# Transposing gathered token rows through memory and VectorE instead of TensorE, in a mixture-of-experts kernel

**Profiler page.** The page is one execution under the profiler, slowest core; times in us unless marked ns, Lnnn a source line. Parts: engine busy times, 40 slices in busy tenths (PEclk is TensorE's granted clock), DMA queues, the critical chain, the costliest instruction groups (busy, mean ns, idle before and its releaser), DMA issues.

```text
span 914.4 us, 19224 instructions
## 1 busy us (share of the span) xinstructions
PE 882.5 (97%) x4624; PEld 774.4 (85%) x4625; DVE 460.7 (50%) x943; ACT 399.2 (44%) x699; POOL 298.9 (33%) x374
## 2 busy tenths in 40 slices
PE   6899989999999999999999999999999999999993
PEld 4688868888888888888999999999999999999993
DVE  5776766447778755435424443344335444354221
ACT  4556453434333334424534544445345544445331
POOL 1000000000003777503344444444444454443442
PEclk9999999999999999999999999999999999999998
DMA  6722433322433354406647666676567666674442
GB/s 243 253 87 101 150 112 119 126 94 73 147 103 105 105 183 134 162 28 188 156 92 183 163 140 140 145 181 162 85 172 172 146 150 129 172 175 81 72 87 36
DMA packets 48355, 122.36 MB, mean 134 GB/s; under 512 B 8064, under 2 KB 8096, under 8 KB 48320
## 3 DMA queue, kind: packets, MB, share of 16 engines
q1 hardware_dynamic: 29440, 82.36, 26.9%
q0 software_dynamic: 18592, 39.04, 23.4%
q10 hardware_dynamic: 288, 0.52, 0.2%
HBM read 93.97 MB, written 27.94 MB: 133 GB/s over the span
## 4 chain that ended last, share of the span: by engine, by line
PE 94%; ACT 2%; DVE 2%; DMA 1%; issue 1%; POOL 0%; SPq 0%; ACTq 0%; POOLq 0%; DVEq 0%
PE ps_gu L1108 19%; PE ps_gu L1110 19%; PE ps_gu L1109 19%; PE ps_sy L1108 10%; PE ps_sy L1109 10%; PE ps_sy L1110 10%; PE ps_gu L1244 3%; PE ps_sy L1226 2%; PE ps_tr L1226 2%; DMA ctx_sb<-in_ctx_t 1%; PE ps_tr L1119 1%; DMA out_rows<-y_ring,scatter_row 1%; ACT hn_ring L398 0%; PE ps_tr L1128 0%; PE ps_tr L1127 0%
## 5 line engine op out<-in xcount | busy, mean ns | idle before, releaser
L1108 PE MATMUL ps_gu<-weights,ht_hi 128*128 x576 | 197.6, 343 | 0.6 <-DVE act_buf L1051 0.6
L1110 PE MATMUL ps_gu<-weights,ht_lo 128*128 x576 | 185.9, 323 | 0.0
L1109 PE MATMUL ps_gu<-weights,ht_hi 128*128 x576 | 185.6, 322 | 0.0
L1355 POOL DMA_INDIRECT out_rows<-y_ring,scatter_row x72 | 114.3, 1588 | 204.6 <-ACT y_ring L549 136.6
L1045 DVE TENSOR_TENSOR at_lo<-ps_gu,at_hi 128x384 fp32r<-128x384 f32 x72 | 40.1, 557 | 263.6 <-ACT at_hi L537 263.6
L1321 POOL DMA_INDIRECT slot_rows<-payload,slot_i x64 | 69.9, 1092 | 279.9 <-DVE slot_i L855 257.2
L1108 PE MATMUL ps_gu<-sht,wsh 128*128 128x512 f32 x352 | 139.2, 396 | 1.4 <-DVE sht L686 1.4
L1109 PE MATMUL ps_gu<-sht,wsh 128*128 128x512 f32 x352 | 138.4, 393 | 0.0
L1110 PE MATMUL ps_gu<-sht,wsh 128*128 128x512 f32 x352 | 138.3, 393 | 0.0
L549 ACT ACTIVATE y_ring<-ps_sy,scatter_row 128x512 f32<-128x512 f32 x72 | 49.6, 689 | 166.4 <-PE ps_sy L1110 105.4
L1108 PEld LDWEIGHTS ps_gu<-weights,ht_hi 128*128 128x128 f32 x576 | 108.7, 189 | 0.9 <-issue 0.9
(11 more groups left out here) (179 smaller groups left out, 1416.6 us busy)
## 6 DMA issues: line engine op xcount, KB each, us to landing
sh_stage<-in_sh SPq DMA_DIRECT2D x44, 768.0 KB, 4.3
stage<-in_gu SPq DMA_DIRECT2D x64, 352.0 KB, 4.8
stage<-in_dn SPq DMA_DIRECT2D x32, 256.0 KB, 4.7
h_rows<-hn_ring SPq DMA_DIRECT2D x16, 256.0 KB, 5.8
out_rows<-acc_first SPq DMA_DIRECT2D x12, 256.0 KB, 2.1
stage<-in_dn SPq DMA_DIRECT2D x16, 192.0 KB, 4.4
acc_first<-in_x SPq DMA_DIRECT2D x2, 1024.0 KB, 9.3
h_ring<-h_rows,gather_row POOLq DMA_INDIRECT x74, 3.6
```

The costliest lines, as they stand in the source:

```text
L1108: pe.matmul(dst, lhs_hi, rhs_hi, start=start, stop=False)
L1109: pe.matmul(dst, lhs_hi, rhs_lo, start=False, stop=False)
L1110: return pe.matmul(dst, lhs_lo, rhs_hi, start=False, stop=stop)
L1355: pool.indirect_dma_start(out, bass.IndirectOffsetOnAxis(ap=scatter_row[:, b, 0:1], axis=0), y_ring[:, b, :], None, bounds_check=TOKENS + ...
```

**Timings so far.**

| | before |
|---|---|
| median of 3 runs | 917.16 us (915.89 to 920.42) |
| profiled execution | 916.55 us, its span 914.4 us |
| PE busy | 882.5 us (97%) |
| PE weight load busy | 774.4 us (85%) |
| DVE busy | 460.7 us (50%) |
| ACT busy | 399.2 us (44%) |
| POOL busy | 298.9 us (33%) |
| HBM read, written | 93.97 MB, 27.94 MB |
| gathers (L1338) | 74, mean 1153 ns on POOL |
| scatters (L1355) | 72, mean 1588 ns on POOL |
| ht_lo (L1041) | mean 680 ns on DVE |
| transposes of h (L1226) | 292, 272 ns each, pipelined |
| chain that ended last | PE 94%, ACT 2%, DVE 2%, DMA 1% |

**Computes.**

```python
def _silu_mul(gu, inter):
    return jax.nn.silu(gu[:, :inter]) * gu[:, inter:]
...
x = hidden_states.reshape(-1, H)            # 2048 x 512
routing_probs = jax.nn.softmax((x @ gate_w.T).astype(jnp.float32), axis=-1)
topk_w, topk_idx = jax.lax.top_k(routing_probs, K)       # 4 of 16
topk_w = topk_w / topk_w.sum(axis=-1, keepdims=True)
combine = (jax.nn.one_hot(topk_idx, E, dtype=x.dtype) * topk_w[..., None]).sum(1)
shared = _silu_mul(x @ shared_gate_up.T, SI) @ shared_down.T     # SI = 1408
shared = shared * jax.nn.sigmoid(x @ shared_gate_vec.T)
def step(acc, ew):
    w_gu, w_d, cw = ew
    h = _silu_mul(x @ w_gu.T, I)                                 # I = 352
    return (acc + h @ w_d.T * cw[:, None], None)
...
x = x + _L0_ffn_ref(_layernorm(x, axis=-1), ...)
```

**Change tried.** GpSimd still gathers the rows of a tile, now into one of four buffers of `h_ring` and 24 tiles ahead (`AHEAD`): 24 gathers before the first tile, and one per step for the rest. SyncE stores each gathered tile to `sorted_rows` with its 512 columns cut in four quarters. ACT's queue loads it back so that a partition holds a quarter (128 columns) of four tokens, and VectorE transposes it in one instruction in squares of 32x32 into `ht_rows` in SBUF, two tiles ahead. ACT and VectorE split `ht_rows` as they split the PSUM bank before. The rows of the gate and up weights are reordered on the host to match. TensorE transposes no h any more. All 76 columns of the slot table are gathered, stored and loaded up to their use.

```diff
-SLOT_COLS = SLOT_TILES + 2
+SLOT_COLS = SLOT_TILES + 4
+AHEAD = 24
+ROWS = 4
+    sorted_dram = nc.dram_tensor("sorted_rows", [SLOT_COLS, KC, P, P], F32, kind="Internal").ap()
...
+        def expert_steps(eng, step, first_step=None):
...
+            if first_step:
+                for b, n in steps_of(eng, 0, SLOT_COLS - AHEAD, ROWS):
+                    first_step(n, b)
+                for b, n in steps_of(eng, SLOT_COLS - AHEAD + 2, SURE_TILES):
+                    step(n, b)
...
+            def store_sorted(n, q):                                    # SyncE
+                sp.wait_ge(gathered[q], (n // ROWS + 1) * 16)
+                at_least(sp, sorted_out[q % 2], n // 2 * 16)
+                dst = sorted_dram[bass.ds(n, 1), :, :, :].rearrange("o i q f -> q (o i) f")
+                sp.dma_start(dst, h_ring[:, q, :].rearrange("q (i f) -> q i f", i=KC)).then_inc(sorted_out[q % 2], 16)
...
             load_unit(walked(sp, NEXT_AT, SLOT_TILES + 1), 1)
+            for n in range(AHEAD // 2):
+                store_sorted(n, n % ROWS)
             for t in range(TILES - GROUP, TILES):
                 store_out(t)
+            for n in range(AHEAD // 2, AHEAD):
+                store_sorted(n, n % ROWS)
...
+            for q, n in steps_of(sp, 0, SLOT_COLS - AHEAD, ROWS):
+                next_unit(n)
+                store_sorted(n + AHEAD, q)
...
+            def load_quarters(n, b):                                   # ACT
+                at_least(act, eht_done, n - 1)
+                act.wait_ge(sorted_out[b], (n // 2 + 1) * 16)
+                src = sorted_dram[bass.ds(n, 1), :, :, :].rearrange("o i (r s) f -> (o i r) (s f)", s=KC)
+                act.dma_start(quarters[:, b, :], src).then_inc(quarters_in[b], 16)
             def ht_high(n, b):
                 act.wait_ge(eht_done, n + 1)
                 at_least(act, eup_done, n - 1)
-                nc.scalar.activation(ht_hi[:, b, :], ps_ht[b][:, :], ACT.Copy).then_inc(ehthi_done, 1)
+                nc.scalar.activation(ht_hi[:, b, :], ht_rows[:, b, :], ACT.Copy).then_inc(ehthi_done, 1)
...
             def step(n, b, split=None):                                # ACT
+                load_quarters(n + 3, (b + 1) % 2)
                 ht_high(n + 1, (b + 1) % 2)
...
+            def transpose_h(n, b):                                     # VectorE
+                dve.wait_ge(quarters_in[b], (n // 2 + 1) * 16)
+                at_least(dve, ehtlo_done, n - 1)
+                v.transpose(ht_rows[:, b, :].rearrange("p (m r s) -> p s m r", m=KC, s=KC),
+                            quarters[:, b, :].rearrange("p (s m f) -> p s m f", s=KC, m=KC)).then_inc(eht_done, 1)
...
                     at_low(n - 1)
                 ht_low(n + 1, (b + 1) % 2)
                 middle(n)
+                transpose_h(n + 2, b)
...
-            def transpose_h(n, b):                                     # TensorE
-                pe.wait_ge(gathered[b % 2], (n // 2 + 1) * 16)
-                at_least(pe, ehtlo_done, n - 1)
-                for k in range(KC):
-                    ins = pe.transpose(ps_ht[b % 2][:, k * P:(k + 1) * P], h_ring[:, b % 2, k * P:(k + 1) * P],
-                                       ident[:, :])
-                ins.then_inc(eht_done, 1)
...
-                transpose_h(n + 1, b + 1)
...
+            def gather_later(k, q):                                    # GpSimd
+                row = slot_tab[:, bass.ds(k + AHEAD, 1), 0:1]
+                g.tensor_copy(gather_row[:, q:q + 1], row.rearrange("p s o -> p (s o)")).then_inc(gather_row_ready, 1)
+                pool.wait_ge(gather_row_ready, k + 1)
+                alone(pool)
+                pool.wait_ge(sorted_out[q % 2], (k // 2 + (AHEAD // 2 - 1)) * 16)
+                alone(pool)
+                gather(q, gather_row[:, q:q + 1])
...
+            for n in range(AHEAD):
+                at_least(pool, sorted_out[n % 2], (n // 2 - 1) * 16)
+                gather(n % ROWS, slot_tab[:, n, 0:1])
+
+            def first_step(k, q):
+                gather_later(k, q)
+                expert_step(k + 2, q % 2)
             def expert_step(n, b):
-                gather(n + 2, b)
-                if not isinstance(n, int):
+                if not isinstance(n, int) or n > 1:
                     scatter(n - 2, b)
...
-        "in_gu": experts.transpose(0, 2, 1),
+        "in_gu": experts.transpose(0, 2, 1).reshape(E, KC, KC, P // KC, GU_W).transpose(0, 2, 1, 3, 4).reshape(E, H, GU_W),
```

More of the change, by code:

```diff
@@ L90, in build @@
         slot_tab = sb("slot_tab", [P, SLOT_COLS, 2], I32)
-        gather_row = sb("gather_row", [P, 2], I32)
+        gather_row = sb("gather_row", [P, ROWS], I32)
         scatter_row = sb("scatter_row", [P, 2, 2], I32)
@@ L154, in build @@
         sj = at("sj", 16384, [P, BLOCKS - 1, S], F32)
-        h_ring = at("h_ring", 0, [P, 2, H], F32)
-        ht_hi = at("ht_hi", 4096, [P, 2, H], F32R)
-        ht_lo = at("ht_lo", 8192, [P, 2, H], F32R)
+        h_ring = at("h_ring", 0, [P, ROWS, H], F32)
+        ht_hi = at("ht_hi", 8192, [P, 2, H], F32R)
         y_ring = at("y_ring", 12288, [P, 2, H], F32)
@@ L168, in build @@
         stage = at("stage", ht_at + HT_BYTES // HT_SLOTS, [P, NCH, GU_W], F32)
+        quarters_at = ht_at + HT_BYTES // HT_SLOTS + 4 * NCH * GU_W
+        quarters = at("quarters", quarters_at, [P, 2, H], F32)
+        ht_rows = at("ht_rows", quarters_at + 4096, [P, 2, H], F32)
+        ht_lo = at("ht_lo", quarters_at + 8192, [P, 2, H], F32R)
         rest_at = ht_at + HT_BYTES
@@ L182, in build @@
         ps_si = [*ps_gu, ps_tr]
-        ps_ht = [ps_tr, ps_sy[0]]
         ps_y = [ps_sy[1], ps_sy[2]]
@@ L194, in build @@
         pad_out = sem("pad_out")
-        gathered = [sem("gathered0"), sem("gathered1")]
+        gathered = [sem(f"gathered{q}") for q in range(ROWS)]
+        sorted_out = [sem("sorted_out0"), sem("sorted_out1")]
+        quarters_in = [sem("quarters_in0"), sem("quarters_in1")]
         sh_in = [sem(f"sh_in{q}") for q in range(RING)]
@@ L279, in load_x @@
                           ).then_inc(x_in[g], 16)
-        def expert_steps(eng, step):
+        def expert_steps(eng, step, first_step=None):
             step(0, 0)
@@ L286, in expert_steps @@
             more = walked(eng, MORE_AT, 0)
-            for b, n in steps_of(eng, 2, SURE_TILES):
-                step(n, b)
+            if first_step:
[3 more added lines that the diff above has]
+                    step(n, b)
+            else:
+                for b, n in steps_of(eng, 2, SURE_TILES):
+                    step(n, b)
             with eng.Fori(0, 2) as half:
@@ L368, in _, with next_unit @@
             load_unit(walked(sp, NEXT_AT, SLOT_TILES + 1), 1)
+            for n in range(AHEAD // 2):
+                store_sorted(n, n % ROWS)
             for t in range(TILES - GROUP, TILES):
                 store_out(t)
-            with sp.Fori(0, SLOT_TILES) as n:
+            for n in range(AHEAD // 2, AHEAD):
+                store_sorted(n, n % ROWS)
+            def next_unit(n):
                 with sp.If(walked(sp, LOAD_AT, n) > 0):
                     load_unit(walked(sp, NEXT_AT, n), walked(sp, UNIT_AT, n) + 2)
+            for q, n in steps_of(sp, 0, SLOT_COLS - AHEAD, ROWS):
+                next_unit(n)
+                store_sorted(n + AHEAD, q)
+            with sp.Fori(SLOT_COLS - AHEAD, SLOT_TILES) as n:
+                next_unit(n)
+            for q in sorted_out:
+                sp.wait_ge(q, SLOT_COLS // 2 * 16)
         @block.scalar
@@ L569, in _ @@
             act.wait_ge(walk_ready, 1)
+            for n in range(3):
+                load_quarters(n, n % 2)
             ht_high(0, 0)
@@ L590, in expert_step @@
                     step(n, b)
-            scaled_y(expert_steps(act, expert_step) - 1, 1)
+            tiles = expert_steps(act, expert_step)
+            scaled_y(tiles - 1, 1)
+            act.wait_ge(quarters_in[0], (tiles // 2 + 2) * 16)
+            alone(act)
         @block.vector
@@ L1036, in _ @@
                         keep_out(t)
+            def transpose_h(n, b):
[3 more added lines that the diff above has]
+                            quarters[:, b, :].rearrange("p (s m f) -> p s m f", s=KC, m=KC)).then_inc(eht_done, 1)
             def ht_low(n, b):
                 dve.wait_ge(ehthi_done, n + 1)
-                v.tensor_tensor(ht_lo[:, b, :], ps_ht[b][:, :], ht_hi[:, b, :], ALU.subtract).then_inc(ehtlo_done, 1)
+                v.tensor_tensor(ht_lo[:, b, :], ht_rows[:, b, :], ht_hi[:, b, :], ALU.subtract).then_inc(ehtlo_done, 1)
             def at_low(n):
@@ L1070, in _ @@
             dve.wait_ge(walk_ready, 1)
+            transpose_h(0, 0)
+            transpose_h(1, 1)
             ht_low(0, 0)
@@ L1256, in down @@
                 ins.then_inc(edown_done, 1)
-            pe.wait_ge(counts_kept, 1)
-            transpose_h(0, 0)
             shared_down(SLOTS - 1)
@@ L1329, in _, with gather @@
```

(22 more changed lines are left out.)

**Outcome.** Slower: a run takes 4.2% more time than it did.

The changed kernel takes 956.41 us (median of 4 runs, 953.29 to 958.86) against 918.62 us for the kernel before in the same runs: ratio 1.0418, 95% interval 1.0392 to 1.0445. It is about 38 us slower, where 900 us were forecast.

The account below looks back on a forecast made before the run. TensorE was taken to set the pace of the expert part. 917 - 31 (transposes) + 8 (slower scatters) + 5 (late first scatter) + 3 (first tile through memory) = 902 us; predicted 900 us, range 883 to 930 us.

Parts of the forecast that it names:

- That TensorE bounds the expert part, and that its transposes count in full: Expert part: TensorE, busy 140.00 of 140.00 us, sets the pace; dropping four transposes gives about 0.43 us per tile, 31 us.
- That 8 us would do for slower scatters: Expert part: added traffic slows scatter landings, some hold back ACT and then TensorE at a 6.3 us step; 8 us lost.
- the way to the other side: Full DMA engines, scatters landing after over 7 us set the step for 52 tiles: about 940 us; slower overall 0.21.
- That VectorE holds the transpose because it is 43% busy: Expert part: VectorE takes a 512-column transpose of estimated 0.7 us at 43% busy, save in steps that split weights.
- That the start costs 8 us: Kernel start: 24 gathers of 1.15 us delay the first scatter, 5 us; first tile's way through memory, 3 us.

**Why the prediction was wrong.**

**The main cause.** The change takes 0.35 us per tile from TensorE and hands the pace to two things that were just hidden behind it, and it starts the expert part late. The steps are read from at_low, which VectorE makes once per tile. 0.35 us is 6.76 less 6.41 us, the mean step of the last tiles, before and after. 21 us are lost at the start (the fifth at_low starts at 472.9 instead of 451.8 us). The 54 steps that follow have a mean of 7.14 us, where 6.70 - 0.35 = 6.35 us should have been: 43 us lost against 19 us won. The last 13 steps win 2 us. 21 + 43 - 19 - 2 is 43 us; the two profiled executions are 42 us apart in their spans, the medians 38 us.

Of the 43 us in the 54 steps nearly all lies in two steps per expert. The 12 steps that split gate/up weights take 7.85 us on average: 18 us above 6.35. The 12 ahead of them, in which the slow scatter is waited for, take 8.05 us: 20 us. The other 30 together lose 4 us. In the chain of work that ended last the scatters hold 24% of the span, where they held 1% before. Such a share is no price: with 12 gathers ahead instead of 24 it is 10% at nearly the same step (7.11 us), since two limits of nearly one size stand side by side. The largest part with a run to show it is the chain of scatters: with the stores and loads in full and VectorE's transpose moved ahead of the splits, cutting each scatter from 128 to 32 rows took the kernel from 957.4 to 934.7 us, and the steps ahead of the splits from 8.15 to 6.85 us. That is a kernel with the moved transpose, and shorter scatters also unload the DMA engines (share 0.65 instead of 0.83); in the changed kernel as it is, the scatters were not shortened.

**That TensorE bounds the expert part, and that its transposes count in full: right, and a little oversized.** The prediction had 0.43 us per tile and 31 us in all, from the distance between matmuls around one group of transposes. With three of the four transposes left out of the kernel before, and nothing added, it fell from 916.5 to 896.3 us. The gain is real; 25 to 27 us (20.2 us x 4/3) is the better number for all four.

**That 8 us would do for slower scatters: the step that failed most.** The prediction had the mechanism (one scatter after the other, landings that get slower) and even named landings over 7 us and a step of over 7 us as the way to the other side, at 940 us. (It counts 52 tiles gathered late. The slot table has 84 columns, not 76, and 24 go ahead, so there are 60.) But its sum took 8 us, beside a median landing of 4.9 us and a step of 6.3 us. The 54 steps alone lost 43 us, and nearly half of that, 20 us, stands in the steps ahead of the splits, in which the slow scatter is waited for. What counts is the sum over an expert, in which one scatter falls into the weight loads. In the kernel before with its seven weight loads drawn together to a burst, that one took up to 9.3 us, and the others followed at mostly 5.4 to 6.1 us: in an expert of four tiles 6.7 to 6.8 us on average, hardly more than TensorE's old step of 6.70 us, and the time did not move (917.7 us). There was next to no reserve in this chain. The change draws the loads together in the same way, since SyncE waits for gathers first (gate/up and down loads 2.9 us apart at 547 us instead of 7.1 us), and raises the median landing to 5.3 us and the worst to 9.8 us. In experts of four tiles its chain of scatters runs at 7.1 to 7.5 us per tile, where TensorE would need 6.35 us. Less bytes alone don't mend it: with a sixteenth of the stored and loaded bytes the steps ahead of the splits fell to 7.10 us, but the mean step was still 7.02 us. In that kernel the scatters hold only 3% of the chain that ended last, and the ring of VectorE and ACT (next paragraph) holds the pace instead. Its loads also took ACT 0.18 us longer to issue. So it takes the added bytes, beside the burst, to put the scatters in front; how the slow landings divide between the two stays open.

**That VectorE holds the transpose because it is 43% busy: wrong twice.** The size was 1.08 us, not 0.7 us (estimated from a subtraction of the same shape). And the busy share says nothing of the order. Behind four weight splits the transpose ends 6.0 us into a step; ACT's split of h waits for it, ACT's split of the product stands behind that, VectorE waits for this one, and TensorE's down for VectorE: 7.8 us for one step in each expert. With the transpose moved ahead of the splits and of the product that step fell to 6.9 us at best and 7.38 us on average, but TensorE's gate then waited 0.64 us for the product. The steps without splits at the end rose from 6.41 to 6.87 us, and the total stayed (957.4 against 956.4 us). With the scatter chain relieved as well, the mean step was 6.73 us, still 0.38 us above 6.35 us: about 20 us over 54 steps. They probably remain with VectorE, ACT and their order, the moved transpose's own price among them, but no run separates them. What share of them a late transpose would have without the scatters was not run, and neither was a transpose behind the product and ahead of the splits, so this part isn't settled in detail.

**That the start costs 8 us: it cost 21 us.** The prediction multiplied 24 gathers by 1.15 us of GpSimd's time. They go through four buffers, and each four wait for a landing (3.6 to 6.6 us) and a store (3.0 to 5.9 us): 59 us instead of 28, ahead of GpSimd's first copy of the scatter's row numbers and the first scatter (449.0 instead of 430.2 us). ACT waited 11.15 us for that copy and TensorE stood still from 440 to 450 us. With 12 gathers ahead instead of 24 the kernel took 943.5 us, 13 us less; 8 us of the late start stayed. In this idle time the granted clock fell to its lower level, too (below).

**What no run tells.** The sum of these parts fits, but the 43 us of the steps are shared by limits that hide one another: the early transpose gave nothing alone, nothing on top of the short prologue (942.6 against 943.5 us) and nothing on top of the small transfers (942.0 against 941.2 us), and part of why is its own price in the steps without splits. A kernel with all of them out of the way at once was not run. The opposite attempt, to keep SyncE's weight loads on time by storing four tiles later, made it worse (1008.6 us), as GpSimd's gathers, and its scatters behind them, then waited 142.9 us for the stores.

**What to carry to other kernels.**

A bottleneck of 100% hides chains that are just as long; before work is taken from it, add up each other chain over a whole period (here one expert, with its one slow scatter), not from the median of one link. A busy share of 43% says that an engine has room, not that it has it at the place where the new instruction stands in its order. And a ring of n buffers that goes through memory costs one round trip per n items, not the issue time of each: keep such a prologue short, or off the queue that the first results need.

**What the runs showed of the hardware.**

The granted clock of TensorE fell after its idle time. It had done nothing for 11.17 us when down began again at 450.22 us, and these matmuls started 0.43 us apart instead of 0.23 us (timeline of the changed kernel; windows of 10 us below it, with the granted clock before the last two numbers):

```profile
450.22 0.79 PE L1164 MATMUL ps_sy<-weights,at_hi 128*128 x1 [11.17 <-DVE at_lo L1098]
450.81 0.63 PE L1165 MATMUL ps_sy<-weights,at_hi 128*128 x1
451.24 0.63 PE L1166 MATMUL ps_sy<-weights,at_lo 128*128 x1
451.66 0.63 PE L1164 MATMUL ps_sy<-weights,at_hi 128*128 x1
```

```profile
440.00:450.00 10.00, 0.00 (x0) 0.00 (x0) 0.59 (x2) 2.05 (x4) 5.89 (x8) 0.59 0.88 248
450.00:460.00 10.00, 9.78 (x41) 8.72 (x42) 3.92 (x7) 2.17 (x4) 4.75 (x8) 0.73 0.95 264
460.00:470.00 10.00, 9.45 (x53) 8.33 (x52) 5.54 (x8) 5.46 (x9) 3.98 (x4) 1.00 0.93 259
```

So a stall of TensorE costs more than its own length. That an idle TensorE is clocked at 1.2 GHz and a busy one at 2.4 GHz is what the Trainium skill says in "TensorE: Matmul & The Clock Gate", section "What's actually happening"; this trace agrees, with 0.43 against 0.23 us from start to start.

VectorE's transpose of 128x512 float32 in squares of 32x32, with a stride on both sides, took 1.07 to 1.11 us, against 0.68 us for a subtraction of that shape. And a load of 8 partitions took ACT 0.53 us to issue, one of 128 partitions 0.35 us.
